# A transformer layer in one kernel: all key tiles added by GpSimd, inner tiles split by VectorE, tasks in two more banks, new first steps

## What was changed

- GpSimd adds key tiles 1, 2 and 3 to tile 0, and the sums are one product with ones. E has five tile places, used in turn, in place of four. All four key tiles' products come in one slot.
- Six of eight inner tiles are made by VectorE from the bank: `hh = max(h, -b1)` rounded, `hl = max(h, -b1) - hh`. The missing b1 is repaired once: the product of b1 with the second weights is subtracted from `b2row`. Tiles 3 and 7 go by ScalarE (`hid`, `hh`) and GpSimd (`hl`).
- F tasks named in IN_L and IN_U use the bank of the sums or of the products.
- Steps -2, -1 and 0 have tables of their own; batch 0's maxima use four banks and wait for the keys head by head; the inner weights' sums are moved to step -1, their clipping to GpSimd, their turning to slots 4 to 19 of step 0; `gst` is doubled, and loads of x and of the weights are issued earlier.

```diff
-TASKS_A = {0: "G1", 5: "V", 9: "X0", 11: "X1", 13: "K", 18: "G0", 29: "R"}
-TASKS_F = {2: "H4", 4: "H5", 5: "H6", 6: "H7", 10: "O0", 12: "O1", 14: "Y0", 17: "Y1", 18: "Y2", 20: "Y3", 21: "T0",
-           23: "T1", 24: "H0", 25: "H1", 27: "H2", 31: "H3"}
-
-PAIR_AT, SUMS_AT = 8, 16
-
-S_LATE = {"O0": 1, "O1": 1, "Y3": 1, "V": 1, "H7": 1, "R": 1}
+TASKS_A = {0: "G1", 8: "V", 10: "X0", 11: "X1", 14: "K", 16: "G0", 28: "R"}
+TASKS_F = {0: "H4", 5: "H5", 7: "H6", 9: "H7", 10: "O0", 12: "O1", 14: "Y0", 15: "Y1", 19: "Y2", 21: "Y3", 22: "T0",
+           23: "T1", 24: "H0", 26: "H1", 28: "H2", 30: "H3"}
+
+IN_L = ("H0", "T1", "Y0", "Y3", "H4", "H3", "H6")
+IN_U = ("H1", "O0")
+
+PROD_AT, SUMS_AT = 17, 19
+
+S_LATE = {"H6": 1, "H1": 1, "O1": 1, "X1": 1, "Y2": 1, "V": 1, "H4": 1, "Y1": 1, "H7": 1}
 
 LEAD = 6
 
 
-V_AT = {"G1": (0, 0), "LT1": (0, 0), "rec1": (1, 0), "back1": (1, 0), "un1": (3, 0), "H4": (3, 1),
-        "ln stats a": (3, 1), "ln stats b": (3, 1), "H5": (4, 0), "H6": (6, 0), "O0": (11, 0), "H7": (11, 1),
-        "O1": (12, 1), "K": (14, 1), "ln2 stats": (15, 0), "Y0": (16, 0), "LT0": (16, 1), "rec0": (17, 0),
-        "back0": (17, 0), "Y1": (18, 0), "Y2": (18, 1), "G0": (19, 0), "Y3": (20, 1), "un0": (21, 0), "T0": (21, 1),
-        "T1": (23, 1), "H0": (23, 1), "H1": (25, 1), "H2": (31, 0), "H3": (31, 1)}
-
-S_AT = {"ln a": 6, "ln b": 7, "ln2 a": 16, "ln2 b": 19}
-G_AT = {"battn": 0, "H4": 0, "pow": 3, "H5": 4, "H6": 7, "H7": 9, "pow2": 18, "b2": 20, "H0": 28, "H1": 28, "H2": 29,
-        "H3": 31}
+V_AT = {"ln stats a": (0, 0), "G1": (0, 0), "ln stats b": (0, 0), "H4": (1, 1), "low4": (1, 1), "LT1": (4, 0),
+        "rec1": (4, 1), "H5": (5, 1), "low5": (6, 1), "back1": (8, 0), "un1": (9, 0), "H6": (9, 0), "low6": (11, 1),
+        "O0": (11, 1), "O1": (13, 1), "K": (15, 0), "ln2 stats": (16, 0), "G0": (16, 1), "Y0": (17, 1), "Y1": (18, 0),
+        "Y2": (18, 1), "LT0": (20, 0), "rec0": (20, 1), "back0": (21, 1), "Y3": (21, 1), "un0": (22, 0),
+        "T0": (22, 1), "T1": (23, 0), "H0": (25, 0), "H1": (26, 1), "low0": (28, 1), "low1": (30, 0), "H2": (30, 1),
+        "low2": (31, 1)}
+
+S_AT = {"ln a": 3, "ln b": 8, "ln2 a": 17, "ln2 b": 17}
+G_AT = {"pow": 3, "battn": 4, "H7": 7, "pow2": 15, "b2": 16, "H3": 31}
+
+FIRST_A = {-1: {0: "G1", 2: "V", 5: "X0", 7: "X1", 10: "K", 16: "G0", 26: "R"},
+           0: {1: "G1", 3: "V", 14: "X0", 16: "X1", 18: "K", 22: "G0", 29: "R"}}
+FIRST_V = {-1: {"G1": (0, 1), "ln stats a": (1, 0), "ln stats b": (1, 1), "K": (11, 1),
+               "G0": (17, 0)},
+           0: {"G1": (1, 1), "ln stats a": (4, 0), "ln stats b": (4, 1), "K": (19, 1),
+               "LT0": (21, 0), "rec0": (22, 0), "back0": (22, 1), "G0": (23, 0), "un0": (24, 0)}}
+FIRST_S = {-1: {"ln a": 4, "ln b": 4}, 0: {"ln a": 11, "ln b": 12}}
+
...
+BY_ACT = (3, 7)
...
+        def maxima(st, n):
+
+            if st.s < -1:
+                return []
+            lo, hi = n + LEAD, n + LEAD + 1
+            if st.s in FIRST_MX:
+                lo, hi = [min(m, max(2 * (m - LEAD - FIRST_MX[st.s]), 0)) for m in (lo, hi)]
+            return [(st.s + 1 + m // SLOTS, m % SLOTS) for m in range(lo, hi)
+                    if st.s + 1 + m // SLOTS < (NB if st.s > 0 else st.s + 2)]
+
+        def mx_bank(b, m):
+
+            banks = (MX[0], MX[1], U, GF) if b == 0 else MX
+            return banks[m % len(banks)], len(banks)
...
+        def bank_name(st, task):
+
+            if st.s >= NB:
+                return LATE[late_place(st, task) % 4]
+            return "L" if task in IN_L else "U" if task in IN_U else "GF"
+
...
+            found = []
+            for gr in range(NG):
+                for first, sum_up in ((PROD_AT, False), (SUMS_AT, True)):
+                    at = 16 * gr + first
+                    if n == at % SLOTS and (st.sm if at < SLOTS else st.out):
+                        found.append((st.s if at < SLOTS else st.s - 1, gr, sum_up))
+            return found
...
+            def first_keys():
+
+                for j in range(2):
+                    for k in range(3):
+                        sp.dma_start(KS[0][k * DC:(k + 1) * DC, j, :].bitcast(F32),
+                                     gst[0][j * DC:(j + 1) * DC, k % 2, :].bitcast(F32)).then_inc(k_first[j], 16)
+                    if j == 0:
+                        sp.wait_ge(g_sent, 16)
+                        sp.wait_ge(mask_done[0], 1)
+                        sp.dma_start(KS[0][3 * DC:KM, 0:G, :].bitcast(F32), gscr[0, :, 0:G, :]).then_inc(k_first[0], 16)
+                        sp.dma_start(xln[:, :, :], x[1].rearrange("(t p) d -> p t d", p=P)).then_inc(x_in, 16)
 
             def keys(p, gr, both=True):
...
+            def clip():
+
+                pool.wait_ge(scale_done, 2)
+                for i, w in enumerate((w1n, *w2n)):
+                    k = min(i, 1)
+                    g.tensor_scalar(w, w, grec[:, k:k + 1], -1.0, ALU.mult, ALU.max).then_inc(clip_done, 1)
+                    pool.wait_ge(clip_done, 2 * i + 1)
+                    g.tensor_scalar(w, w, 1.0, MAGIC, ALU.min, ALU.add).then_inc(clip_done, 1)
 
...
                         norm(1, s - 1)
                     if st.sm:
                         gr, kt, j = n // 16, n // 4 % NT, n % G
-                        if kt in (1, 2):
+                        if kt > 0:
                             pool.wait_ge(e_done, s * SLOTS + n + 1)
                             if kt == 1 and j == 0:
                                 wait(pool, l_full, s * NG + gr)
-                            if kt == 2:
-                                pool.wait_ge(es_done, (s * NG + gr) * 8 + j + 1)
-                            first = E[:, 0, j, :] if kt == 1 else esum[:, j, :]
-                            g.tensor_tensor(esum[:, j, :], first, E[:, kt, j, :], ALU.add).then_inc(es_done, 1)
+                            if kt > 1:
+                                pool.wait_ge(es_done, (s * NG + gr) * 12 + (kt - 2) * 4 + j + 1)
+                            q = (s * NG + gr) * NT
+                            first = E[:, q % NE, j, :] if kt == 1 else esum[:, j, :]
+                            g.tensor_tensor(esum[:, j, :], first, E[:, (q + kt) % NE, j, :], ALU.add).then_inc(es_done, 1)
+                    for i, f in enumerate(BY_ACT):
+                        if n == G_AT[f"H{f}"] and st.has_f(f"H{f}"):
+                            pool.wait_ge(hha_done, st.f_batch(f"H{f}") * NA + i + 1)
+                            g.tensor_tensor(hl[:, f, :], hid[:, i, :], hh[:, f, :], ALU.subtract).then_inc(hla_done, 1)
...
-                        if j == 0:
-
-                            wait(act, pv_full, (g - 1) * NT + kt + 1)
-                            if kt == 0:
-                                wait(act, es_done, (g - 1) * 8 + 4)
-                            if kt == 2:
-                                wait(act, es_done, g * 8)
-                            if kt == 3:
-                                wait(act, l_full, g)
+                        q = g * NT + kt
+                        if j == 0 and q >= NE:
+
+                            g1, kt1 = divmod(q - NE, NT)
+                            wait(act, pv_full, q - NE + 1)
+                            wait(act, es_done, g1 * 12 + max(kt1, 1) * 4)
                         act.wait_ge(st_full, s * SLOTS + n + 1)
-                        a.activation(E[:, kt, j, :], ST[n % 2][:, :], ACT.Exp, scale=SCALE).then_inc(e_done, 1)
+                        a.activation(E[:, q % NE, j, :], ST[n % 2][:, :], ACT.Exp, scale=SCALE).then_inc(e_done, 1)
...
-                elif kind == "H":
-                    b = st.f_batch(task)
+                elif kind == "H" and i in BY_ACT:
+                    k = BY_ACT.index(i)
+                    made = st.f_batch(task) * NA + k + 1
                     act.wait_ge(gf_full, n + 1)
-                    made, count = hl_made(b, i - 4)
-                    wait(act, made, count)
-                    a.activation(hid[:, i % 4, :], bk[:, :], ACT.Relu, bias=b1col[:, i:i + 1]).then_inc(h_free, 1)
+                    wait(act, hla_done, made - NA)
+                    a.activation(hid[:, k, :], bk[:, :], ACT.Relu, bias=b1col[:, i:i + 1]).then_inc(ha_free, 1)
+                    act.wait_ge(ha_free, made)
+                    a.activation(hh[:, i, :], hid[:, k, :], ACT.Copy).then_inc(hha_done, 1)
...
-                    v.tensor_copy(b1col[:, :], GF[:, 0:NF]).then_inc(b1_done, 1)
+                    v.tensor_copy(b1col[:, :], GF[:, 0:NF])
+                    v.tensor_scalar(nb1[:, :], GF[:, 0:NF], -1.0, 0.0, ALU.mult, ALU.add).then_inc(b1_done, 1)
                 else:
...
+                if n == TURN_AT + 12:
+
+                    dve.wait_ge(turn_full, 4)
+                    v.tensor_copy(b1wide, nb1[:, :, None].broadcast_to([P, NF, P])).then_inc(b1_wide, 1)
+                if n == TURN_AT + 24:
+                    dve.wait_ge(b1w2_full, 1)
```

(132 more changed lines are left out.)

263 lines of the change are left out of this document (125 added, 138 removed).

## The program it belongs to

```python
x = x + attention(layernorm(x))
x = x + inner(layernorm(x))
# attention: 8 heads; queries and keys of 128 + 32 columns that come from
# latents of 32 columns (W_DQ, W_DKV) and a shared W_KR; softmax over all 512 keys
scores = einsum('bhsd,bhtd->bhst', q, k) * scale
o = einsum('bhst,bhtd->bhsd', softmax(scores), v) ; return o @ W_O + b_O
# inner: d_ff 1024, weights rounded to -1, 0, 1
def quantize(W): return clip(round(W / (mean(abs(W)) + 1e-5)), -1, 1)
h = relu(einsum('bsf,fd->bsf', x, quantize(W1)) + b1)
out = einsum('bsf,df->bsd', h, quantize(W2)) + b2
```

## The kernel as it stood

| what | value |
| --- | --- |
| median of 3 runs | 990.65 us |
| the profiled execution | 991.84 us |
| its span | 990.0 us |
| TensorE matmul busy | 906.2 us (92%) |
| VectorE busy | 679.0 us (69%) |
| GpSimd busy | 605.9 us (61%) |
| ScalarE busy | 550.1 us (56%) |

### Profiler output for the unedited kernel

One profiled execution on the slowest core, in us unless ns is written; L12 is line 12 of the kernel. 1 busy time (PEld: TensorE's weight loads), 2 busy tenths in 40 slices (PEclk: granted clock), 3 DMA queues, 4 the chain that ended last, 5 costly groups with the idle time before them and its releaser, 6 DMA issues.

```text
span 990.0 us, 14342 instructions
## 1 busy us (share of the span) xinstructions
PE 906.2 (92%) x5036; PEld 581.5 (59%) x5036; DVE 679.0 (69%) x1301; ACT 550.1 (56%) x985; POOL 605.9 (61%) x553
## 2 busy tenths in 40 slices
PE   5768798999999999999999999999999999998897
PEld 4334444565666666575656665665656666665576
DVE  4567757777777777777777777777777677764354
ACT  3236655556666565656656665755566665546442
POOL 2005443758768585858686684847587685859460
PEclk8566968999999999999999999999999999999999
DMA  4331211303131221304031312213031312110100
GB/s 118 96 119 41 77 42 26 92 8 108 26 97 41 69 71 39 100 17 115 16 101 33 97 41 67 73 31 108 8 109 30 93 42 77 41 43 1 43 17 27
DMA packets 51063, 59.42 MB, mean 60 GB/s; under 512 B 9552, under 2 KB 36496, under 8 KB 50928
## 3 DMA queue, kind: packets, MB, share of 16 engines
q1 hardware_dynamic: 49168, 57.23, 21.4%
q10 hardware_dynamic: 1824, 1.28, 0.6%
HBM read 21.25 MB, written 8.91 MB: 30 GB/s over the span
## 4 chain that ended last, share of the span: by engine, by line
PE 78%; ACT 9%; DVE 7%; issue 2%; SPq 2%; POOL 1%; DMA 1%; POOLq 0%
PE bU L983 12%; PE bST L998 11%; PE bMX L1017 11%; PE bGF L1091 7%; PE bGF L1092 6%; PE bGF L1079 5%; PE bGF L1100 5%; PE bGF L1101 4%; PE bL L972 3%; PE bGA L1050 3%; PE bL L974 3%; ACT CQX L651 2%; DVE yl L852 2%; PE bGF L1085 2%; ACT yh L678 2%
## 5 line engine op out<-in xcount | busy, mean ns | idle before, releaser
L581 ACT ACTIVATE E<-bST 128x512 f32<-128x512 f32 x512 | 293.8, 595 | 207.2 <-PE bST L998 204.8
L770 DVE TENSOR_REDUCE shift<-bMX 128x1 fp32r<-128x512 f32 x512 | 338.2, 684 | 101.3 <-PE bMX L1017 98.6
L1017 PE MATMUL bMX<-KS,CQX 98*128 98x512 f32 x512 | 232.2, 459 | 24.4 <-DVE shift L770 14.7
L500 POOL TENSOR_TENSOR esum<-E 128x512 f32<-128x512 f32 x128 | 162.7, 1296 | 124.1 <-ACT E L581 124.1
L998 PE MATMUL bST<-CQS,KS 106*128 106x512 f32 x512 | 224.9, 443 | 11.4 <-ACT E L581 11.3
L500 POOL TENSOR_TENSOR esum<-esum,E 128x512 f32<-128x512 f32 x128 | 165.5, 1309 | 24.1 <-ACT E L581 24.1
L476 POOL TENSOR_TENSOR hl<-hid,hh 128x512 fp32r<-128x512 f32 x116 | 152.4, 1329 | 34.2 <-DVE hh L855 34.2
L998 PEld LDWEIGHTS bST<-CQS,KS 106*128 106x128 f32 x512 | 98.7, 193 | 94.3 <-issue 55.6
L1017 PEld LDWEIGHTS bMX<-KS,CQX 98*128 98x128 f32 x512 | 103.0, 202 | 66.5 <-DVE shift L770 40.7
L855 DVE CAST hh<-hid 128x512 fp32r<-128x512 f32 x128 | 85.6, 669 | 68.3 <-ACT hid L684 68.3
L983 PE MATMUL bU<-E,V 128*32 128x512 f32 x1024 | 127.8, 618 | 0.0
(11 more groups left out here) (181 smaller groups left out, 1130.1 us busy)
## 6 DMA issues: line engine op xcount, KB each, us to landing
KS<-gst SPq DMA_DIRECT2D x366, 64.0 KB
xln<-in_L_attn_h_t SPq DMA_DIRECT2D x16, 512.0 KB, 5.1
x<-in_L_attn_h_t SPq DMA_DIRECT2D x16, 512.0 KB, 4.1
out<-ob SPq DMA_DIRECT2D x64, 128.0 KB, 1.9
CQS<-CQX SPq DMA_DIRECT2D x16, 192.0 KB, 2.5
KS<-gst ACTq DMA_DIRECT2D x18, 64.0 KB
E<-in_L_attn_W_O SPq DMA_DIRECT2D x1, 1024.0 KB
hid<-in_L_ffn_W SPq DMA_DIRECT2D x1, 1024.0 KB, 6.6
```

The lines of the kernel that those rows point to most:

```text
L500: g.tensor_tensor(esum[:, j, :], first, E[:, kt, j, :], ALU.add).then_inc(es_done, 1)
L581: a.activation(E[:, kt, j, :], ST[n % 2][:, :], ACT.Exp, scale=SCALE).then_inc(e_done, 1)
L770: v.reduce_max(shift[p][:, t, KM + head:KM + head + 1], MX[m % 2][:, :], AX.X).then_inc(mx_done, 1)
L1017: mm(MX[m % 2][:, :], CQX[p][:, t * P:(t + 1) * P], KS[p][0:KM, head, :], start=True, stop=True).then_inc(mx_full, 1)
```

## Forecast, written ahead of the run

TensorE was taken to bound the kernel: 990.65 - 33.9 (sums) - 8 (banks) + 6 (split's stalls) - 20 (start) + 2 (bias correction) = 936.75, rounded to 937 us. Range: 916 to 960 us, 8 times in 10.

## Measured

The edit saved 7.9% of the run time.

The kernel after takes 913.5 us (median of 4 runs, 912.57 to 914.0) against 991.59 us before (4 runs): a ratio of 0.921, 95% interval 0.9193 to 0.9227, so 78 us less.

A forecast was written before the change was run, and what follows sets the result against it.

The forecast's parts named there:

- TensorE sets the pace: Mid-run, TensorE is busy 54.08 of 56.00 us, more than any other engine, so work leaving it leaves the time.
- The sums: On TensorE, the second half of the sums goes because GpSimd adds the last key tile too: 33.9 us less.
- GpSimd stays off the path: GpSimd gets 54 us more work, 3.4 per batch, about 43 of 53 us busy, without setting the time.
- The banks: Inner tasks also use the banks of sums and products, so TensorE's bank waits around them shrink: 8 us less.
- The split by VectorE: VectorE swaps 32 casts for 96 operations at about 0.67 us, 43 us more work: 6 us of new stalls.
- The start: Earlier weights, keys awaited by head, four banks and GpSimd clipping cut early idling and low clock: 20 us less.
- The rival: VectorE over 80% returns maxima banks late, 4 us more per batch, first steps stall: about 1000 us; slower had 0.04.
- bias correction: Six small matmuls added to repair the bias: 2 us more.

## Afterwards

### Why the prediction was right and wrong

The prediction was 937 us, faster. The direction was right, the measured 913.5 us is 23.5 us lower and below the range of 916 to 960 us. The main cause of the outcome: TensorE bounds the kernel, and the change takes work and waits off it, 54.9 to 50.5 us in a step, by a package whose parts need each other. In spans, 990.0 to 911.5 us, it divides into 26 us for the sums, up to 26 us for VectorE's split of six inner tiles, and 27 us for slots, banks, tile places and first steps. GpSimd's third additions take 25 us off (with them undone alone: 938.6 us), but only with the split: without it they cost 26 us, from 965.49 us with both undone to 991.85 us with the split undone alone.

- *"TensorE sets the pace, what leaves it leaves the time."* Right. TensorE is busy 54.60 of 56 us after the change, and 1.7 us of sums taken off a step shortened it by 1.7 us, from 52.2 to 50.5 us.
- *The sums, 33.9 us by the busy row.* Right mechanism, the term too large: 25 us. The busy time of overlapping matmuls counts their overlap; start to start, the trace of before gives 0.85 us for each of the 32 sets, 27 us.
- *GpSimd stays off the path.* Right for the kernel as changed, 42.99 of 56 us. But the prediction gave the split no price for making that true. With the split alone undone GpSimd is busy 49.97 of 56 us, the small norm operations come late, ScalarE waits 3.7 us for them in a step, and TensorE 2.5 us for the exponential behind.
- *The banks, 8 us.* Not borne out as a term of its own. A second bank alone, in the old slots, brought 3 us (987.6 us against 990.42 us). One bank in the new kernel, with some remainders moved so that this was possible, cost 260 us, as VectorE holds a tile's bank through two operations. New slots, banks, five places for E and new first steps together, with the sums and the six split tiles made as before (tiles 3 and 7 rounded by ScalarE, as after), took 965.49 us, a ratio of 0.9751: 27 us of span, of which 10 at the start, 20 in the steps, and 3 given back at the end.
- *The split by VectorE (it makes six of eight inner tiles straight from the bank), charged 6 us of new stalls.* This is the step that failed, and its sign was wrong: it brought 12 to 26 us. With the sums back on TensorE in both, the kernel with the split took 938.6 us and without it 965.49 us. It takes Relus off ScalarE, remainders off GpSimd, and VectorE's casts off the way of GpSimd. The cast was priced at its mean, 0.67 us; in the kernel before it took 411 ns where it began with GpSimd idle, 773 ns otherwise and 1.8 us at most. The new operations took 0.73 to 0.75 us at every call. Without the split, with the sums on TensorE, TensorE waited in each step 0.42 us for a maximum of VectorE and 0.45 us for ScalarE's V; with it, for neither. In all TensorE was idle 0.6 us longer in a step, half of the 1.2 us by which the step differs. Of the 26 us of span between those two kernels 12 are in the steps; the rest is at the end and is partly due to GpSimd making the last remainders in that kernel, which in the kernel before VectorE makes.
- *The start, 20 us.* Too large: the first exponential came 10.4 us sooner, 66.1 against 76.5 us, and the third batch's first exponential 11.4 us sooner, 174.1 against 185.5 us, although that counts the sums too. TensorE's busy time between 50 and 75 us rose only from 14.96 to 17.72 us, and the granted clock there stayed at 0.64 of full speed, a stretch spent partly at the lower of its two levels, 1.2 and 2.4 GHz.
- *The rival, VectorE over 80% and the banks of the maxima late.* VectorE did reach 83%, and it did not happen: after 231 us TensorE waits for no maximum, as in the kernel before.

So, in spans, the sums were forecast at 34 us and gave 26; the split at -6 and gave up to 26; banks, start and bias correction at 8 + 20 - 2 = 26 and gave 27 with the slots and the fifth place. That the last two agree is luck: the start gave 10 us and not 20, and the steps 20 where 8 were counted. If all 14 us at the end belong to where the last remainders are made, the split is worth 12 us and the rest 41. What stays open: how much of the 20 us in the steps is due to the slots and how much to the banks or the fifth place for E, which were not taken apart; how much of the split's gain is due to the casts and how much to a relieved ScalarE, for whose Relus VectorE stood 15.5 us from 287 to 600 us without the split (0.6 us for the bank with it); and how much of the loss without the split would go with slots laid out for it. Of the 2 us a step that left TensorE's busy time beside the sums the trace names no wait. The bias correction, the first steps and the rounding of tiles 3 and 7 by ScalarE were not tried alone.

### What to carry to other kernels

Price a removed group of matmuls by the time from its first start to the next group's first start, not by its busy row. When work moves between engines, ask what each other change of the package makes room for: here the change without its split was worth next to nothing (991.85 us, a step of 54.6 against 54.9 us), and with it 78 us. And look at an operation's least and greatest duration before using its mean: here the cast's were 392 and 1805 ns, and the difference was time in which it waited for GpSimd.

### What the runs showed of the hardware

In the kernel before, VectorE's 128x512 cast from SBUF to SBUF took 392 to 428 ns where it began with no GpSimd operation under way (37 casts), and where one was under way it ended 0.28 us or more behind it (91 casts, up to 1805 ns). The wait goes both ways: 45 of the 59 GpSimd operations of this size that began during a cast took over 1.35 us, and in the kernel after, which has no such cast on VectorE in its steps, none of 416 did. VectorE's split operations, which read a bank, stayed within 726 to 752 ns beside a GpSimd that was busy 74% of the span.

The granted clock fell behind waits: in the kernel with one bank, where TensorE was idle 9.2 of 56 us from 287 to 343 us, it was 0.91 of full speed in that stretch. Behind a wait of 2.37 us it was 0.57 from 337 to 341 us, so mostly at 1.2 GHz, and the 128x512 matmuls took 0.63 us there, against 0.39 to 0.40 us just before. In the kernel after, idle 1.4 of 56 us, it was 1.00 (2.4 GHz).
